# One wide causal selection pair per quarter of the heads instead of one pair per half quarter

## The chip, the cores and the metric

The kernel runs on one core of one Trainium2 chip. The metric is the device time of one execution, in microseconds (us). Before the change three runs gave 763.42, 766.09 and 768.42 us, a median of 766.09 us. All inputs and outputs are float32.

## What is computed

The model is a chain of two layers, each an attention and a mixture of experts with a residual and a norm behind it. The input is 8 sequences of 256 tokens with 128 features, and attention has 16 heads of 8 features. The first layer's attention looks only at log-spaced offsets. The second layer has two causal attentions over all 256 keys, one over normalised line coordinates and one over a latent projection, and these two are what the change touches:

```python
# first causal attention ("lines")
logits = einsum('bhtc,bhsc->bhts', q, Jk) * 6 ** -0.5
logits = where(causal[None, None], logits, -inf)
attn = softmax(logits, axis=-1)
o = einsum('bhts,bhsd->bhtd', attn, v)
# second causal attention ("latent")
scores = einsum('bqhd,bkhd->bhqk', q, k) / sqrt(8)
scores = where(tril(ones((S, S))), scores, -1e9)
out = einsum('bhqk,bkhd->bqhd', softmax(scores, axis=-1), v)
```

## The kernel before

The whole batch stays in SBUF. Each engine has its own program, written as lists of steps that `pipelined` runs over the 8 sequences, each step with an offset that says how many sequences ahead it works. There is no planner: the order within an engine is the order of these lists, and engines meet only at semaphores. The first layer and its experts take some 310 us of the span, then come the line attention (about 318 to 428 us of the span), the latent attention (about 448 to 640 us) and the last experts.

In both causal attentions the 16 heads of a sequence are worked in four quarters r = 0 to 3 of four heads each, and the four heads of a quarter sit in four groups g of the partition rows of the packed queries and keys. For one quarter:

- TensorE, `key_scores` (L1624, and L1629 in the latent attention), writes scores transposed, keys on partitions and queries along the row, into four PSUM banks, one for each group. The keys 0 to 127 meet all 256 queries, the keys 128 to 255 only the queries 128 to 255, so a bank holds 384 columns: column blocks 0 and 2 of 128 are the ones that the diagonal crosses, block 1 is fully allowed. The banks are filled in two pairs, and each pair raises `s_ready`.
- ScalarE, `probabilities` (L705), takes the exponential of a pair of banks into `probs` (128 x 768 at a time) and raises `exp_done`. There are two of these for a quarter, 128 in all. `probs` has two buffers, used by quarters of even and odd r.
- GpSimd (POOL), `causal` (L532), zeroes what lies above the diagonal in blocks 0 and 2 of all four groups, and raises `masked`.
- TensorE, `attend_ones` in the line attention (L1656) and `attend` in the latent one (L1644), waits for `masked` of the whole quarter and multiplies with the values.

GpSimd has other steps between the four `causal` steps of a sequence. In the line attention its list is: `mask_v` (L522), causal 0, `line_products` (L541), causal 1, causal 2, `ln_scale` (L468), causal 3, `copy_x` (L511). In the latent attention: `mask_v`, causal 0, causal 1, `keep_sum` (L580), `ln_scale`, causal 2, causal 3, `low_weights_of` (L570), `low_hidden` (L497). TensorE's list of the line attention is key_scores 0, line_project (L1572), turn_heads (L1668), key_scores 1, attend 0, turn_divided (L1675), turn_lines, line_output (L1680), key_scores 2, turn_sum (L1382), attend 1, key_scores 3, pack 0 to 3 (L1605), attend 2, turn_rows (L1391), attend 3. VectorE waits for `ln_scale` before it writes the normed rows (L951, L955), which turn_rows turns; before that it computes the line products of a later sequence (L1122, L1129) and after it their norms (L1134 to L1160). ScalarE moves the divided heads out in `features_out` (L728), which stands behind the two exponentials of quarter 1.

Of the kernel before, what the change touches and what calls it, by code (L numbers as in the profile page):

```python
# [12 lines left out]
ALU = mybir.AluOpType  # L13
# [3 lines left out]
P = 128  # L17
# [144 lines left out]
def wait_apart(eng, always, *waits):  # L162


    for _, value in waits:
        eng.compute_val(value)
    eng.wait_ge(*always)
    for s, v in waits:
        eng.wait_ge(s, v)
# [19 lines left out]
def build(nc, d_x, d_wa, d_w1, d_w2, d_cols, d_rows, d_b2, d_wl, d_watt, d_wkv, d_w3, d_w4, d_const, const_at, d_out):  # L189
    with ExitStack() as ctx:  # L190
        places = {}

        def sb(name, shape, dt=F32):
            places[name] = -(-nc.sbuf_base // 32) * 32
            return ctx.enter_context(nc.sbuf_tensor(name, shape, dt))
# [98 lines left out]
        probs = sb("probs", [P, 2, 4, 3 * P])  # L294
# [29 lines left out]
        def sems(names):  # L324
            return [sem(n) for n in names.split()]
# [3 lines left out]
        loaded, selected, setup, finished = sems("loaded selected setup finished")  # L329
# [19 lines left out]
        s_ready, exp_done, masked, av_done, inv_ready, on_ready, ht_ready, attention_loaded, attention_setup = sems(  # L349
            "s_ready exp_done masked av_done inv_ready on_ready ht_ready attention_loaded attention_setup")  # L350
# [69 lines left out]
        def _(pool):  # L420
# [104 lines left out]

            def causal(b, r, att=0):
                n = att * B + b
                for pair in range(2):
                    wait_apart(pool, (setup, 1), (exp_done, 8 * n + 2 * r + pair + 3))
                    for k in (0, 2):  # L530
                        blocks = probs[:, r % 2, 2 * pair:2 * pair + 2, k * P:(k + 1) * P]
                        last = pool.affine_select(out=blocks, in_=blocks, compare_op=ALU.is_ge, fill=0.0, base=0,  # L532
                                                  pattern=[[0, 2], [1, P]], channel_multiplier=-1)
                last.then_inc(masked, 1)

            def line_products(b):
# [11 lines left out]
            for b in range(B - 4, B - 2):  # L548
# [9 lines left out]
            ln_scale(B - 1, 1)  # L558

            pipelined(pool, [(mask_v, 1), (bind(causal, 0), 1), (line_products, 3), (bind(causal, 1), 1),  # L560
                             (bind(causal, 2), 1), (of_layer(ln_scale, 2), 0), (bind(causal, 3), 1), (copy_x, 4)], skip=3)


# [13 lines left out]
            def keep_sum(b):  # L577
                pool.wait_ge(z_ready, 3 * B + b + 1)

                pool.tensor_tensor(xt[:, tokens(b)], xt[:, tokens(b)], zt[:, :], ALU.add).then_inc(xt_ready, 1)  # L580

            pipelined(pool, [(of_layer(mask_v, 1), 1)] + [(lambda b: causal(b, 0, 1), 1), (lambda b: causal(b, 1, 1), 1),
                             (keep_sum, 0), (of_layer(ln_scale, 3), 0), (lambda b: causal(b, 2, 1), 1),
                             (lambda b: causal(b, 3, 1), 1), (low_weights_of, 1), (low_hidden, 0)])
# [1300 lines left out]
```

## Time and profile before

| | us |
|---|---|
| median of three runs (lowest, highest) | 766.09 (763.42, 768.42) |
| the profiled execution | 766.49 |
| its span in the trace | 764.7 |
| TensorE busy / weight loads busy | 678.3 / 497.6 |
| VectorE busy | 504.1 |
| ScalarE busy | 375.3 |
| GpSimd busy | 259.7 |
| all selections of L532, 256 of them | 102.4 |
| all exponentials of L705, 128 of them | 97.5 |

TensorE's granted clock has a mean of 0.96 of full speed. The profiled execution lies 0.4 us above the median, and 1.8 us of it lie outside the span. A row of instructions in the trace reads: start in the span (us), length (us), engine, line of the kernel, operation, tile written from tile read, shape, how many were merged into the row, and in brackets the idle time before it and what ended it. Instructions of one engine overlap at their ends, so a merged row is shorter than the count times the length of one.

### The profile page before, as it was taken

Reading aid. Unit: us, or ns where it says so; the run is one execution under the profiler, and the core shown is the slowest. Engines: PE = TensorE matmul, PEld = TensorE weight load, DVE = VectorE, ACT = ScalarE, POOL = GpSimd, SP = SyncE. Lnnn points to the kernel's source line nnn. Section 1 sums busy time; section 2 is a strip of 40 time slices with the busy share of each in tenths; the row PEclk is TensorE's granted clock in tenths of the full one; section 3 lists DMA queues with packets and bytes.
Section 4 is the critical chain, followed back from the end, with each engine's and each line's share of the span. In section 5 each row is a group of like instructions: output and inputs, shape, how many; then the busy total and the mean of one; then the engine's idle time right before and its main releaser. Section 6 shows DMA issues by size and latency. Waiting matters only on the chain.

```text
span 764.7 us, 14959 instructions
## 1 busy us (share of the span) xinstructions
PE 678.3 (89%) x5242; PEld 497.6 (65%) x5242; DVE 504.1 (66%) x1154; ACT 375.3 (49%) x608; POOL 259.7 (34%) x507
## 2 busy tenths in 40 slices
PE   7999999887899998778888879989998988889994
PEld 5788878666677776456565546655565555667773
DVE  3476776576578888668873436544554575778986
ACT  1212220633776765367777443444444435666662
POOL 6543541713000001577775223452434253000001
PEclk8999999989999999999999779999999999999998
DMA  8600000000000001400000000000000000000000
GB/s 305 247 1 1 0 0 1 0 1 1 1 1 0 1 1 54 167 1 3 0 0 2 2 0 2 2 3 0 0 0 0 1 2 1 1 0 15 14 8 22
DMA packets 6226, 16.44 MB, mean 22 GB/s; under 512 B 1360, under 2 KB 4256, under 8 KB 5024
## 3 DMA queue, kind: packets, MB, share of 16 engines
q1 hardware_dynamic: 4736, 7.98, 3.0%
q0 software_dynamic: 1440, 7.80, 2.8%
q8 instruction: 31, 0.51, 0.3%
q14 instruction: 19, 0.16, 0.1%
HBM read 14.80 MB, written 1.05 MB: 21 GB/s over the span
## 4 chain that ended last, share of the span: by engine, by line
PE 48%; issue 22%; DVE 19%; ACT 6%; POOL 4%; DVEq 0%; ACTq 0%; POOLq 0%; DMA 0%; SPq 0%
PE psum L1331 4%; PE psum L1644 3%; ACT probs L705 3%; PE psum L1747 2%; DVE head_max L1223 2%; PE psum L1624 2%; PE psum L1495 2%; PE psum L1496 2%; PE psum L1497 2%; PE psum L1367 2%; PE psum L1512 2%; PE psum L1656 2%; PE psum L1750 2%; PE psum L1514 2%; POOL probs L532 2%
## 5 line engine op out<-in xcount | busy, mean ns | idle before, releaser
L468 POOL TENSOR_TENSOR rstd<-var,half 128x2 f32<-128x2 f32 (+1 forms) x40 | 30.6, 764 | 314.3 <-DVE var L933 274.2
L532 POOL TENSOR_SCALAR_AFFINE_SELECT probs<-probs 128x256 f32<-128x256 f32 x256 | 102.4, 435 | 59.8 <-ACT probs L705 59.2
L705 ACT ACTIVATE probs<-psum 128x768 f32<-128x768 f32 x128 | 97.5, 812 | 18.7 <-PE psum L1629 12.5
L1081 DVE TENSOR_TENSOR h_gated<-h_act,psum 128x1024 f32<-128x1024 f32 x64 | 78.0, 1219 | 26.8 <-ACT h_act L673 18.0
L1088 DVE TENSOR_TENSOR h_lo<-h_gated,h_hi 128x1024 fp32r<-128x1024 f32 x64 | 78.0, 1219 | 0.6 <-ACT h_hi L682 0.4
L682 ACT ACTIVATE h_hi<-h_gated 128x1024 fp32r<-128x1024 f32 x64 | 68.0, 1063 | 20.4 <-PE psum L1514 16.8
L717 ACT ACTIVATE packs<-psum 128x512 fp32r<-128x512 f32 x64 | 36.7, 606 | 76.3 <-PE psum L1606 76.2
L1222 DVE TENSOR_REDUCE head_max<-psum 128x2 f32<-128x256 f32 x64 | 26.9, 421 | 63.8 <-PE psum L1750 63.8
L1512 PE MATMUL psum<-h_hi,down_hi 128*128 128x512 f32 x128 | 51.6, 403 | 3.7 <-DVE h_lo L1088 3.6
L457 POOL TENSOR_TENSOR prod<-qt,kt 128x256 f32<-128x256 f32 (+8 forms) x68 | 46.3, 717 | 22.0 <-PE psum L1331 13.9
L1495 PE MATMUL psum<-x_hi,up_hi 128*128 128x512 f32 x128 | 50.5, 394 | 0.0
L1513 PE MATMUL psum<-h_lo,down_hi 128*128 128x512 f32 x128 | 50.3, 393 | 0.0
L1514 PE MATMUL psum<-h_hi,down_lo 128*128 128x512 f32 x128 | 50.3, 393 | 0.0
L1497 PE MATMUL psum<-x_hi,up_lo 128*128 128x512 f32 x128 | 50.2, 392 | 0.0
L673 ACT ACTIVATE h_act<-psum,cols 128x512 f32<-128x512 f32 x64 | 40.6, 689 | 11.5 <-PE psum L1497 11.5
L1367 PE MATMUL psum<-yt,wa 128*128 128x256 f32 x160 | 44.2, 401 | 0.5 <-DVE yt L889 0.5
L1223 DVE TENSOR_REDUCE head_max<-psum 128x2 f32<-128x512 f32 x64 | 43.6, 681 | 0.0
L1624 PE MATMUL psum<-packs 32*128 32x128 f32 (+1 forms) x512 | 39.4, 305 | 3.8 <-DVE head_max L1223 1.8
L820 ACT ACTIVATE h_act<-psum 128x1024 f32<-128x1024 f32 x32 | 32.8, 1026 | 16.8 <-PE psum L1497 16.8
L1605 PE MATMUL psum<-qk_hi,rep 128*128 128x256 f32 x128 | 38.7, 329 | 2.6 <-ACT packs L717 1.8
L1624 PEld LDWEIGHTS psum<-packs 32*128 32x128 f32 x512 | 27.8, 188 | 19.7 <-issue 12.8
L1644 PE MATMUL psum<-probs,v_masked 128*32 128x128 f32 (+1 forms) x512 | 37.8, 359 | 0.0
(273 smaller groups left out, 1571.4 us busy)
## 6 DMA issues: line engine op xcount, KB each, us to landing
rep<-d_const POOLq DMA_DIRECT2D x1, 2048.0 KB, 13.1
up_hi<-d_w POOLq DMA_DIRECT2D x2, 1024.0 KB, 12.0
down_hi<-d_w POOLq DMA_DIRECT2D x2, 1024.0 KB, 14.0
w_up<-d_w SPq DMA_DIRECT2D x1, 1280.0 KB, 9.6
w_down<-d_w SPq DMA_DIRECT2D x1, 1280.0 KB, 14.1
w_up<-d_w SPq DMA_DIRECT2D x1, 1024.0 KB, 4.7
w_down<-d_w SPq DMA_DIRECT2D x1, 1024.0 KB, 7.1
d_out<-xn SPq DMA_DIRECT2D x8, 128.0 KB, 1.8
```

What stands on the lines that cost most here:

```text
L532: last = pool.affine_select(out=blocks, in_=blocks, compare_op=ALU.is_ge, fill=0.0, base=0, pattern=[[0, 2], [1, P]], channel_multiplier=-1)
L682: act.activation(h_hi[:, u % 2, :, :], h_gated[:, u % 2, :, :], ACT.Copy).then_inc(h_hi_ready, 1)
L705: act.activation(probs[:, r % 2, 2 * pair:2 * pair + 2, :], psum[:, 2 + 2 * pair:4 + 2 * pair, 0:3 * P], ACT.Exp, scale=(LINE_SCALE, SCALE ...
L1081: dve.tensor_tensor(h_gated[:, u % 2, :, :], h_act[:, u % 2, :, :], bank[2 + u % 2][:, None, :].to_broadcast([P, HC, W]), ALU.mult).then_i ...
L1088: dve.tensor_tensor(h_lo[:, u % 2, :, :], h_gated[:, u % 2, :, :], h_hi[:, u % 2, :, :].bitcast(F32), ALU.subtract).then_inc(h_lo_ready, 1)
L1367: last = pe.matmul(ps_o[:, 0:L], wa[:, 3, :], yt[:, o, :], start=(o == 0), stop=(o == NW - 1))
L1495: pe.matmul(out, w, hi, start=True, stop=False)
L1497: last = pe.matmul(out, w_rest, hi, start=False, stop=True)
L1512: pe.matmul(ps_o, w, h_hi[:, u % 2, c, :], start=(layer == 1 and u == 0 and c == 0), stop=False)
L1514: last = pe.matmul(ps_o, w_rest, h_hi[:, u % 2, c, :], start=False, stop=(u == E - 1 and c == HC - 1))
L1624: last = pe.matmul(bank[2 + g][:, c0:c0 + L - t0], k[:, (c0 // L) * P:(c0 // L + 1) * P], q[:, t0:], start=(t0 == 0), stop=not att, skip_g ...
L1644: last = pe.matmul(out[32 * g:32 * g + 32, t0:L], v, p, start=(r == 0 and t == 0), stop=(r == 3 and t == 1))
```

## The change

The step `causal` waits once for a quarter, for the exponential of the second pair (the counter value of `pair = 1` in the old code, 8n + 2r + 1 + 3), and then issues two selections that each cover all four groups, one for column block 0 and one for block 2. Before, it waited for each pair and issued two selections of two groups each. The elements that are selected, the place of the step in GpSimd's lists and the one increment of `masked` for a quarter stay as they were.

```diff
             def causal(b, r, att=0):
                 n = att * B + b
-                for pair in range(2):
-                    wait_apart(pool, (setup, 1), (exp_done, 8 * n + 2 * r + pair + 3))
-                    for k in (0, 2):
-                        blocks = probs[:, r % 2, 2 * pair:2 * pair + 2, k * P:(k + 1) * P]
-                        last = pool.affine_select(out=blocks, in_=blocks, compare_op=ALU.is_ge, fill=0.0, base=0,
-                                                  pattern=[[0, 2], [1, P]], channel_multiplier=-1)
+                wait_apart(pool, (setup, 1), (exp_done, 8 * n + 2 * r + 4))
+                for k in (0, 2):
+                    blocks = probs[:, r % 2, :, k * P:(k + 1) * P]
+                    last = pool.affine_select(out=blocks, in_=blocks, compare_op=ALU.is_ge, fill=0.0, base=0,
+                                              pattern=[[0, 4], [1, P]], channel_multiplier=-1)
                 last.then_inc(masked, 1)
```

## Rows read from the trace of the kernel before

**Rows 1.** The page: shares of the chain; groups (count, busy us, mean ns, idle before).
```profile
PE 48%; issue 22%; DVE 19%; ACT 6%; POOL 4%; DVEq 0%; ACTq 0%; POOLq 0%; DMA 0%; SPq 0%
...
L532 POOL TENSOR_SCALAR_AFFINE_SELECT probs<-probs 128x256 f32<-128x256 f32 x256 | 102.4, 435 | 59.8 <-ACT probs L705 59.2
L705 ACT ACTIVATE probs<-psum 128x768 f32<-128x768 f32 x128 | 97.5, 812 | 18.7 <-PE psum L1629 12.5
```

**Rows 2.** Line 532 in the line attention: min/median/max ns, who waited (us, times).
```profile
L532 POOL TENSOR_SCALAR_AFFINE_SELECT probs<-probs x128: 401/409/858, 317.8 to 426.0; 128x256 f32<-128x256 f32 x128
...
  PEld psum L1656: 10.3, 15
  PE psum L1656: 7.3, 14
```

**Rows 3.** Line 532 in the latent attention, who waited.
```profile
  PEld psum L1644: 0.5, 2
```

**Rows 4.** Timeline of GpSimd and ScalarE, one sequence of the line attention.
```profile
362.19 1.80 POOL L532 TENSOR_SCALAR_AFFINE_SELECT probs<-probs 128x256 f32<-128x256 f32 x4 [0.59 <-ACT probs L705]
...
365.53 1.58 POOL L532 TENSOR_SCALAR_AFFINE_SELECT probs<-probs 128x256 f32<-128x256 f32 x4
...
367.96 1.89 POOL L532 TENSOR_SCALAR_AFFINE_SELECT probs<-probs 128x256 f32<-128x256 f32 x4 [0.85 <-ACT probs L705]
...
370.72 1.52 ACT L705 ACTIVATE probs<-psum 128x768 f32<-128x768 f32 x2
...
371.67 1.80 POOL L532 TENSOR_SCALAR_AFFINE_SELECT probs<-probs 128x256 f32<-128x256 f32 x4 [0.85 <-ACT probs L705]
```

**Rows 5.** Timeline of TensorE, same stretch.
```profile
364.05 0.86 PE L1656 MATMUL psum<-probs,v_ones 128*32 128x256 f32 x16 [0.20 <-POOL probs L532]
...
364.83 0.44 PE L1675 MATMUL psum<-ident,o_rows 128*128 128x128 f32 x2
...
367.68 0.86 PE L1656 MATMUL psum<-probs,v_ones 128*32 128x256 f32 x16
...
371.62 0.86 PE L1656 MATMUL psum<-probs,v_ones 128*32 128x256 f32 x16
```

**Rows 6.** The chain of waits, same stretch (start us, us, what).
```profile
365.38 0.39 ACT ot L728
...
373.07 0.41 POOL probs L532
...
373.53 0.86 PE psum L1656 x16
```

**Rows 7.** GpSimd copies by shape, and two selections (timeline).
```profile
L522 POOL COPY v_masked<-v_rows 128x128 f32 x12 | 3.2, 294 | 35.5 <-PE psum L1644 35.5
...
L511 POOL COPY xs<-xt 128x256 f32 x3 | 1.2, 397 | 0.0
...
371.67 0.77 POOL L532 TENSOR_SCALAR_AFFINE_SELECT probs<-probs 128x256 f32<-128x256 f32 x2 [0.85 <-ACT probs L705]
```

**Rows 8.** Timeline: the other two selections of that quarter, VectorE beside them.
```profile
372.39 1.08 POOL L532 TENSOR_SCALAR_AFFINE_SELECT probs<-probs 128x256 f32<-128x256 f32 x2
...
372.14 0.70 DVE L1134 TENSOR_TENSOR line_sq_<-line_a 128x384 f32<-128x384 f32 x1
```

**Rows 9.** Timeline: quarter 1 of the last sequence, line attention.
```profile
419.69 1.49 POOL L532 TENSOR_SCALAR_AFFINE_SELECT probs<-probs 128x256 f32<-128x256 f32 x4 [1.39 <-ACT probs L705]
...
421.24 0.86 PE L1656 MATMUL psum<-probs,v_ones 128*32 128x256 f32 x16
```

**Rows 10.** Timeline of the latent attention: quarter 0 of sequence 2, quarter 2 of sequence 0.
```profile
500.10 1.50 POOL L532 TENSOR_SCALAR_AFFINE_SELECT probs<-probs 128x256 f32<-128x256 f32 x4 [1.67 <-ACT probs L705]
...
502.32 0.66 PE L1644 MATMUL psum<-probs,v_masked 128*32 128x256 f32 x8
...
458.07 1.49 POOL L532 TENSOR_SCALAR_AFFINE_SELECT probs<-probs 128x256 f32<-128x256 f32 x4 [3.90 <-ACT probs L705]
...
459.59 0.66 PE L1644 MATMUL psum<-probs,v_masked 128*32 128x256 f32 x8
```

## The prediction

> **What bounds the kernel.** I read the page first. TensorE is busy for 678.3 of 764.7 us and carries about half of the chain of waits; GpSimd is busy for a third of the span and carries 4% of the chain. The 256 selections are 102.4 us of its work [rows 1]. By shares alone, halving their number looks free. So the second view is line 532 by attention: who waited for it. In the line attention TensorE's multiplications with the values stood waiting for the selections in 14 or 15 of 32 quarters (matmuls 7.3 us, weight loads ahead of them 10.3 us) [rows 2]. In the latent attention it was twice in 32, for 0.5 us [rows 3]. The change is therefore decided in the line attention, by what lies between a quarter's second exponential and its attend.
>
> The third view, the timeline of one sequence there (a period of about 13.7 us), shows which quarters are exposed. The selections of quarter 0 end at 363.99 and its attend starts at 364.05; those of quarter 3 end at 373.47, its attend starts at 373.53: 0.06 us, no slack. Quarter 1 ends at 367.11 and its attend starts at 367.68, a slack of 0.57; quarter 2 ends at 369.85, attend at 371.62, a slack of 1.77 [rows 4, 5]. Quarter 3 stands on the chain itself: its last selection, then its attend at 373.53 [rows 6]. Quarter 0 is on it by a detour: behind its attend TensorE turns the divided heads (364.83 to 365.27), and ScalarE moves them out at 365.38, a piece of the chain; subtracting some 0.06 for the signal, that leaves 0.05 of slack [rows 5, 6].
>
> **The change, part by part.** Removed: two selections of a quarter and one wait, 128 selections in all. Removed also is the head start: before, the selections of the first pair ran beside the second exponential. Nothing is moved between queues, and no DMA is touched.
>
> The duration of a 128x512 selection is in no row, so it is bounded. One 128x256 selection takes 409 ns [rows 2]; two in a row take 0.77 us, so the next starts 0.36 us after the one before [rows 7]. The nearest rows for a slope are GpSimd's copies: 128 elements 294 ns, 256 elements 397 ns, thus 0.80 ns an element and some 190 ns fixed [rows 7]. The 256 copy and the 256 selection cost nearly the same, so I take the same slope: 409 + 256 x 0.80 = 614 ns, and 0.36 + 0.21 = 0.57 us from one start to the next. The lower bound is no growth, 409 ns. The upper bound is growth in proportion to the spacing: 0.72 us from start to start, 0.77 us long. The Trainium skill, "GPSIMD Engine Reference", section "Performance pitfalls for Q7 kernels", gives 2.03 cycles an element for a compare-and-select body and 1.03 when unrolled by two. An estimate from that page at 1.2 GHz is 433 ns or 220 ns for 256 more elements; the first is more than the whole 0.36 us spacing seen here, so the trace fits the second.
>
> Now the path. Two exponentials take 1.52 us and one 0.81 to 0.82 [rows 1, 4], so in quarter 3 the first ends at 371.54 and the second at 372.24; the first selection starts at 371.67, 0.13 after its exponential [rows 4]. In an undisturbed quarter (quarter 1 of the last sequence) the four selections end at 421.18, which is 1.49 + 0.13 after the first exponential and so 0.92 after the second [rows 9]. After the change the quarter needs, from the second exponential, 0.13 + 0.57 + 0.61 = 1.31 us. **Loss on an exposed quarter: 1.31 - 0.92 = 0.39, say 0.40 us.** With the bounds: 0.13 + 0.36 + 0.41 = 0.90, no loss, or 0.13 + 0.72 + 0.77 = 1.62, a loss of 0.70.
>
> VectorE disturbs some quarters. In quarter 3 the last two selections take 1.08 us where an undisturbed pair takes 0.77, beside a VectorE operation from 372.14 to 372.84 [rows 7, 8]. One such stall of about 0.3 us falls into a quarter before, and I let one fall into it after. The stall then cancels in the difference.
>
> The sum over the line attention, from the selection ends against the attend starts of each quarter (the patterns are those of rows 4, 5 and 9):
> - Sequences 2 to 5, the steady ones: quarters 0 and 3 exposed, 2 x 0.40 less the 0.05 of slack, 0.75 x 4 = 3.0 us.
> - Sequence 6, the same two: 0.8 us. Sequence 7: quarters 0, 1 and 2 exposed, 1.2 us, one of them in [rows 9].
> - Sequence 1: quarter 0 exposed, 0.4; in quarter 3 a stall had already held the selections back, 0.1.
> - Sequence 0: quarter 1 found GpSimd late with all four selections behind the second exponential; there two wide ones are shorter, (0.57 + 0.61) against (3 x 0.36 + 0.41) = -0.3. Quarter 3: 0.1.
> - Quarters 1 and 2 of the steady sequences cost nothing: the cover is TensorE's transposes and packs, whose slack of 0.57 and 1.77 holds 0.40. If that cover went, each would add 0.4.
>
> Together 5.3 us. As a check, 14 waits x 0.40 = 5.6 [rows 2].
>
> What queues behind the later selections on GpSimd: `line_products` starts 0.4 later behind quarter 0, and quarter 1 behind it gives 0.3 back, inside its 0.57. `ln_scale` behind quarter 2 comes 0.4 later, and VectorE's normed rows with it; they are turned before attend 3, which is late by more itself. `copy_x` behind quarter 3 feeds the next sequence's projection well after. All this moves with the 0.75 and adds nothing of its own.
>
> In the latent attention quarter 0 ends at 501.60 and its attend starts at 502.32, slack 0.72; quarter 3 has several us, and quarter 2 follows `ln_scale` late, with all four selections behind the exponentials, where the change saves 0.3 that nobody waits for. Quarter 2 of sequence 0 is exposed (459.56 against 459.59) [rows 10]; with quarter 0 of the last sequence, the two waits of [rows 3], I count 0.3 + 0.2 = 0.5 us.
>
> Sum: 5.3 + 0.5 = +5.8 us on the profiled execution's 766.49, so 772.3. That execution lies 0.4 over the median of the runs shown, so the forecast for a median is **772 us**, 0.8% slower.
>
> **Rivals.**
> - *The wide selection grows in proportion.* 0.70 a quarter, 15 exposed quarters, 10.5 us, and with 0.3 more in the latent attention about 777 us. [...] Against: it costs what a plain copy of its size costs. The skill page above has this rule in its first figure: by it alone a quarter would lose 0.87 and the time be near 779. Chance 0.13.
> - *The longer selections stall VectorE.* Each read of `probs` now lasts half as long again, and VectorE's operations on two SBUF tiles, which feed the lines and the divided heads of quarter 0, wait behind it. If each of the 16 quarters 0 and 3 adds another stall of 0.3, that is 4.8 us, 777 us. It decides once VectorE is later than the 0.3 us it is ahead of the turn at 364.83. The Trainium skill, "SBUF — State Buffer", tells of such a pair as an exclusive lock held for the whole instruction, the later one blocked; rows 8 agree in that the selections were longer by the overlap. Chance 0.12.
> - *Not slower: GpSimd's fixed cost rules.* If the cost of a selection is mostly per instruction, the pair after the second exponential costs what the pair there cost before (0.90 against 0.92), and quarter 1 of the first sequence and each stall hit twice before give 0.3 to 0.7 back. It decides where a 128x512 selection is under about 430 ns. The time would be 765.5 us. Something like it also comes out if the loop regains the 0.4 in waits that I took as rigid. For it: 22% of the chain is issue time. Against: the two copy sizes. Chance 0.20.
> - *It doesn't do what it says* (the four-group pattern is split into more instructions and the time stays): 766 us, chance 0.02. *Faster by over 1%*: no quarter saves over 0.4 us, and most savings fall where nobody waits; chance 0.03.
> - The forecast's own case, 769 to 775.5 us: chance 0.50.
>
> **The numbers.** A measurement of this kernel tells about 1% from no change, 7.7 us: slower begins at 773.8. Of my own case some 0.14 lies above that, and the two slow rivals bring it to 0.36 with part of their spread; faster is 0.03; the rest, 0.61, is within 1%. The range is 766.5 to 778.5: it takes in the upper bound of the selection (777) and leaves out most of the not-slower case below and little above.
>
> **What would show it.** In the changed trace line 532 has 128 selections of 128x512 at about 610 ns and busy near 80 us; in an exposed quarter the attend starts 1.37 us after the second exponential ends; the period of the line attention is 14.4 to 14.5 us for 13.7, and the latent attention keeps its period of about 26 us. A selection near 770 ns proves the first rival. VectorE operations beside selections over 0.3 us longer than now prove the second. A period of 13.7 with selections of 610 ns would mean that quarters 0 and 3 were not rigid, and the path through the divided heads is where I would have erred.

## The result and the profile after

The changed kernel took 776.62 us (median of four runs, 773.95 to 779.07), the kernel before 767.25 with its fourth run. That fourth run, 780.39 us, is over 1.5% above the fastest, and such slow runs are left out of every ratio and fit below, so the ratio compares 776.62 with 766.09. It is 1.0138, with a 95% interval of 1.0073 to 1.0204: slower, by 10.6 us or between 5.6 and 15.7. The forecast was 772 us, 5.8 us slower, with a range of 766.5 to 778.5. The time lies in the range and the sign is right, but the loss was nearly twice the forecast, and the interval only just reaches down to 5.8. The rest of this document is mostly about the other half.

The page after, busy times and the selections' group:

```profile
PE 687.7 (88%) x5242; PEld 502.3 (65%) x5242; DVE 506.0 (65%) x1154; ACT 376.0 (48%) x608; POOL 241.3 (31%) x379
...
L531 POOL TENSOR_SCALAR_AFFINE_SELECT probs<-probs 128x512 f32<-128x512 f32 x128 | 83.2, 674 | 91.2 <-ACT probs L704 91.2
```

GpSimd has 128 instructions and 18 us of work less than before (259.7), and the kernel is slower: its idle time in front of the selections has grown from 59.8 [rows 1] to 91.2 us. All lines below the edit are one lower than before. The view of line 531, all 64 quarters, lengths as min/median/max and then who waited (us, times):

```profile
L531 POOL TENSOR_SCALAR_AFFINE_SELECT probs<-probs x128: 628/635/1056, 319.8 to 649.3; 128x512 f32<-128x512 f32 x128
...
  PE psum L1655: 11.0, 17
```

A wide selection takes 635 ns where 614 was forecast. Matmuls of the line attention wait for masks 17 times for 11.0 us, before 14 times for 7.3 [rows 2]. The timeline of one sequence after, quarter 0 and then quarter 3:

```profile
366.16 1.53 POOL L531 TENSOR_SCALAR_AFFINE_SELECT probs<-probs 128x512 f32<-128x512 f32 x2 [1.30 <-ACT probs L704]
...
367.74 0.86 PE L1655 MATMUL psum<-probs,v_ones 128*32 128x256 f32 x16 [0.64 <-POOL probs L531]
...
374.40 1.52 ACT L704 ACTIVATE probs<-psum 128x768 f32<-128x768 f32 x2
...
376.06 1.54 POOL L531 TENSOR_SCALAR_AFFINE_SELECT probs<-probs 128x512 f32<-128x512 f32 x2 [1.09 <-ACT probs L704]
...
377.65 0.86 PE L1655 MATMUL psum<-probs,v_ones 128*32 128x256 f32 x16 [0.56 <-POOL probs L531]
```

Quarter 3's exponentials end at 375.93 (374.40 + 1.52), the masks at 377.60: 1.67 us. Before, the same distance was 1.24 (373.47 - 372.24, [rows 4]). (Distances are taken before rounding, so sums of the rows can be 0.01 off.) In quarter 0 it is 1.66 for 1.23. The period of a steady sequence is 14.55 us for 13.70, and 14.55 - 13.70 = 0.85 is, to 0.01, the 0.43 of quarter 0 and the 0.43 of quarter 3.

Now the same by stretches (length us, busy time and instructions of PE, PEld, DVE, ACT, POOL, granted clock, DMA share, GB/s): five sequences of the line attention, from attend 3 of sequence 1 to that of sequence 6; from the last attend there to the first of the latent attention; the latent attention's first sequence. First before:

```profile
346.14:414.18 68.04, 60.29 (x682) 40.83 (x682) 51.50 (x157) 52.50 (x89) 49.80 (x111) 1.00 0.00 1
427.00:453.40 26.40, 21.26 (x128) 14.27 (x127) 12.19 (x33) 8.50 (x17) 3.69 (x9) 0.65 0.00 1
453.40:477.52 24.12, 22.06 (x256) 14.11 (x255) 11.48 (x23) 9.48 (x16) 7.20 (x19) 0.96 0.01 2
```

and after:

```profile
348.56:420.77 72.21, 60.55 (x683) 40.76 (x683) 54.07 (x159) 53.36 (x90) 43.94 (x71) 1.00 0.00 1
434.18:462.04 27.86, 22.46 (x128) 14.67 (x127) 12.19 (x33) 8.50 (x17) 2.72 (x6) 0.62 0.00 1
462.04:488.14 26.10, 24.02 (x256) 14.84 (x255) 11.52 (x23) 9.57 (x17) 6.79 (x12) 0.88 0.01 2
```

The first stretch gives 4.2 us away at a full clock: waiting for masks. The other two give away 1.5 and 2.0 us, and no matmul waits for a mask there, before or after; what differs is the clock, 0.62 for 0.65 and 0.88 for 0.96. The 12.6 us between the two profiled spans split so: 2.3 before the first attend, where no instruction is changed and the trace has 6.8 us more at the half clock (1.2 GHz for 2.4); 4.9 in the line attention, from its first attend to its last; 1.5 between the attentions; 2.8 in the latent attention, first attend to last; 1.1 behind it, with 3.0 us more at the half clock. So two theories were to be told apart: **A**, the masks of the exposed quarters are the whole effect, and the clock a matter of the single run; **B**, the change also costs clock.

### The profile page after: what moved, and what is told of

Same layout as the page of the kernel before. It is cut to its first block, busy times and chain, and to the rows that moved or that the text cites. A ratio compares the mean times of both kernels' runs of the same rounds, so it can differ in the third digit from the quotient of the medians.

```text
span 777.2 us, 14731 instructions
## 1 busy us (share of the span) xinstructions
PE 687.7 (88%) x5242; PEld 502.3 (65%) x5242; DVE 506.0 (65%) x1154; ACT 376.0 (48%) x608; POOL 241.3 (31%) x379
## 4 chain that ended last, share of the span: by engine, by line
PE 47%; issue 22%; DVE 18%; ACT 7%; POOL 4%; DVEq 0%; ACTq 0%; POOLq 0%; DMA 0%; SPq 0%
PE psum L1330 4%; ACT probs L704 3%; PE psum L1643 3%; PE psum L1746 3%; PE psum L1655 2%; DVE head_max L1222 2%; POOL probs L531 2%; PE psum L1494 2%; PE psum L1496 2%; PE psum L1495 2%; PE psum L1366 2%; PE psum L1511 2%; PE psum L1749 2%; PE psum L1623 2%; PE psum L1513 2%
## 5 line engine op out<-in xcount | busy, mean ns | idle before, releaser
L531 POOL TENSOR_SCALAR_AFFINE_SELECT probs<-probs 128x512 f32<-128x512 f32 x128 | 83.2, 674 | 91.2 <-ACT probs L704 91.2
L672 ACT ACTIVATE h_act<-psum,cols 128x512 f32<-128x512 f32 x64 | 40.5, 687 | 12.6 <-PE psum L1496 12.6
L1643 PE MATMUL psum<-probs,v_masked 128*32 128x128 f32 (+1 forms) x512 | 39.7, 375 | 0.7 <-POOL probs L531 0.7
## 6 DMA issues: line engine op xcount, KB each, us to landing
rep<-d_const POOLq DMA_DIRECT2D x1, 2048.0 KB, 12.4
```

The costliest lines, as they stand in the source:

```text
L1643: last = pe.matmul(out[32 * g:32 * g + 32, t0:L], v, p, start=(r == 0 and t == 0), stop=(r == 3 and t == 1))
```

## The experiments

All ratios are to runs of the kernel before on the same chip. A profile comes with one execution only, but every timed run has its span and its mean granted clock, and since the clock has two levels, 2 x (1 - clock) x span is the time that a run spent at the half clock. Over 67 runs of the kernel before a straight line through these pairs is span = 744.2 + 0.35 x half-clock time (which was 52 to 80 us there, mean 64.7). So I give for each kernel also its **span at no half clock**: mean of span - 0.35 x half-clock time (0.349 before rounding), minus 744.2. This is worked out, not measured. Its standard error is 0.2 to 0.5 us (1.1 for e8), but the four groups of runs of the kernel before lie 0.6 us below to 0.4 above the line themselves, so a difference under 1 us tells little; and kernels over 80 us lie a little outside what the line was fitted to.

| kernel | median us | ratio (95%) | half-clock us | less the clock | five sequences, profiled us |
|---|---|---|---|---|---|
| before | 766 to 769 | 1 | 64.7 | 0 | 68.0 |
| after, first runs | 776.62 | 1.0138 (1.0073, 1.0204) | 72.9 | +5.2 | 72.2 |
| e1 after, again | 777.56 | 1.0131 (1.0080, 1.0182) | 71.7 | +6.7 | 72.2 |
| e2 line only | 779.93 | 1.0158 (1.0108, 1.0209) | 80.7 | +5.9 | 73.2, 3.4 at half clock |
| e3 latent only | 768.97 | 1.0003 (0.9969, 1.0037) | 64.6 | +0.3 | 68.0 |
| e4 late four | 776.93 | 1.0116 (1.0065, 1.0167) | 60.5 | +10.2 | 75.7, 3.4 at half clock |
| e5 covered quarters | 770.80 | 1.0023 (0.9986, 1.0059) | 68.3 | +0.4 | 69.3, 3.4 at half clock |
| e6 exposed quarters | 778.30 | 1.0126 (1.0068, 1.0184) | 81.6 | +4.5 | 70.8 |
| e7 pair blocks | 768.58 | 0.9983 (0.9947, 1.0019) | 68.9 | -1.6 | 67.3 |
| e8 one wide | 781.65 | 1.0143 (1.0082, 1.0205) | 81.0 | +6.2 | 76.3, 6.8 at half clock |
| e9 pair, reordered | 781.57 | 1.0176 (1.0141, 1.0212) | 87.6 | +4.6 | 81.3, 27 at half clock |
| e10 before, reordered | 781.48 | 1.0179 (1.0137, 1.0220) | 83.9 | +6.1 | 76.2, 14 at half clock |
| e11 small in 0 and 2 | 769.69 | 1.0006 (0.9971, 1.0042) | 72.3 | -1.7 | 66.9 |
| e12 small in 0 | 767.85 | 0.9993 (0.9958, 1.0027) | 70.2 | -2.5 | 67.7, 3.4 at half clock |

### e1, e2, e3: again, and each attention alone

e1 is the changed kernel. e2 and e3 put the changed step ahead of the old one under a condition, `att == 0` in e2 and `att == 1` in e3:

```diff
+                if att == 0:
+                    wait_apart(pool, (setup, 1), (exp_done, 8 * n + 2 * r + 4))
+                    for k in (0, 2):
+                        blocks = probs[:, r % 2, :, k * P:(k + 1) * P]
...
+                                                  pattern=[[0, 4], [1, P]], channel_multiplier=-1)
+                    last.then_inc(masked, 1)
+                    return
                 for pair in range(2):
                     wait_apart(pool, (setup, 1), (exp_done, 8 * n + 2 * r + pair + 3))
```

> The changed kernel as it is, timed again. Theory A (path): the loss is the 0.43 us by which the masks of quarters 0 and 3 of the line attention end later, +5.2 us there (the profile after: 14.55 us a sequence for 13.70), and what lay beyond it in the first profile (+7 us, much of it in stretches at the half clock) was partly chance: the median is 5 to 8 us above the kernel before. Theory B (clock): the later masks also cost TensorE its granted clock behind the line attention: 10 to 12 us above, with the stretch between the two attentions longer at the half clock again.

> Wide selections in the line attention alone, the latent attention as before. Theory A: all of the loss is here: +5.2 us inside the line attention, period 14.55 us, and the whole time within 1 us of the changed kernel. Theory B: the same line attention, and the clock stretch behind it as long as in the changed kernel, +10 us. A theory that the latent attention lost as much (quarter 0 of its sequences had a slack of only 0.40 us in two of them): this kernel is 3 us or more faster than the changed one.

> Wide selections in the latent attention alone, the line attention as before. Theory A: its period stays near 26.1 us on average, the masks have 0.7 us of slack or several, and the time is 0 to 1 us above the kernel before. Theory B gives the same unless the clock is lost here, then +2 to +5 us.

e1 repeats the first result, 8.5 us above its neighbours of before; its profile gives 5.4 us away in the line attention and only 0.1 before it, so the 2.3 us there in the first profile belonged to that one execution. The loss is in the line attention: e2 has all of it (ratio 1.0158), e3 none (1.0003). But e2 was to be within 1 us of the changed kernel, and its median is 2.4 us above that of e1; its 12 us over the kernel before lie nearer theory B's +10 than theory A, with 80.7 us at the half clock for e1's 71.7. The rival that the latent attention lost as much falls. Without the clock e2 and e3 are +5.9 and +0.3, together the +5.2 and +6.7 of the whole change. The latent attention's first sequence took 26.1 us in the profiles of after, e1 and e2 and 24.2 in that of e3, whose masks there are the wide ones, so the latent masks don't make those 2 us. Those 2 us looked like theory B's: late masks in the line attention, and a lower clock behind it. The later runs take that back. The same stretch took 24.4 us in e4, whose masks are the latest of all, and 26.3, 26.2 and 26.0 in e5, e11 and e12, whose line attention is no slower than before. It is a matter of the clock (6.2 us at the half clock in after, 6.4 in e5, 1.9 in before, 1.7 in e4), and in this stretch it does not follow the masks.

### e4: the late wait without the wide selection

```diff
+                wait_apart(pool, (setup, 1), (exp_done, 8 * n + 2 * r + 4))
                 for pair in range(2):
-                    wait_apart(pool, (setup, 1), (exp_done, 8 * n + 2 * r + pair + 3))
                     for k in (0, 2):
                         blocks = probs[:, r % 2, 2 * pair:2 * pair + 2, k * P:(k + 1) * P]
```

> The four selections of 128x256 as before, but all behind one wait for the second exponential: the wait of the change without its wide selections. Theory A: the mask ends 0.13 + 3 x 0.36 + 0.41 = 1.62 us after the second exponential, 0.70 later than before and 0.27 later than in the changed kernel, in about 13 exposed quarters: +9 us in the line attention (period about 15.1 us), 3.5 us slower than the changed kernel. If instead the width of the selection is the harm (VectorE shut out for longer), this kernel is no slower than the changed one.

Quarter 0 of a steady sequence:

```profile
364.69 1.51 ACT L705 ACTIVATE probs<-psum 128x768 f32<-128x768 f32 x2
...
366.32 1.85 POOL L532 TENSOR_SCALAR_AFFINE_SELECT probs<-probs 128x256 f32<-128x256 f32 x4 [1.22 <-ACT probs L705]
...
368.23 0.86 PE L1656 MATMUL psum<-probs,v_ones 128*32 128x256 f32 x16 [0.93 <-POOL probs L532]
```

The masks end 1.98 us after the second exponential, 0.75 later than before, and 1.93 in quarter 3, 0.69 later. The period is 15.14 us, 1.44 over the one before: again the sum of the two to 0.01 us. Without the clock the kernel is 10.2 us slower, as theory A's +9 had it. The expectation that it is 3.5 us slower than the changed kernel failed in the timed runs (776.93 for 777.56), because this kernel spent 60.5 us at the half clock and the changed one 72. In the loop the order is as expected (15.14 us a sequence for 14.55). The head start is therefore what the change gives away: the wait alone costs more than the wait and the wide selections together.

### e5, e6: quarters with slack, quarters without

The edit is that of e2 and e3 with other conditions. e5:

```diff
+                if att == 1 or r in (1, 2):
```

and e6:

```diff
+                if att == 0 and r in (0, 3):
```

> Wide selections in quarters 1 and 2 of the line attention and in the whole latent attention, that is in all quarters that had slack; quarters 0 and 3 of the line attention as before. Theory A (path): the steady sequences keep their period, 68.0 us for five of them, and the time is that of the kernel before, within 1.5 us; only the last sequence, where quarters 1 and 2 are exposed, loses 0.4 to 0.8 us. A theory by which GpSimd's longer instructions shut out VectorE wherever they stand: the period grows here too, by 0.2 us or more.

> The reverse: wide selections in quarters 0 and 3 of the line attention alone. Theory A: the whole of the loss inside the loop, 72.2 us for the five steady sequences (period 14.5 us), and the whole time near that of the wide line attention, 8 to 11 us above the kernel before. If the loss were shared among all quarters: about half of it.

e5 leaves the period at 13.71 us and the time at 1.0023, as theory A had it, but not because nothing moved. Quarter 0's masks, four small selections as before, end 0.91 us after the second exponential there and not 1.23: VectorE no longer stands in their way. The period doesn't fall by this 0.32, because TensorE now waits a little for the divided heads instead (one sequence of e5; us, times, longest):

```profile
PE psum L1683 <- DVE o_rows L1193: 0.2, 1, 0.2
```

The chain of waits of e5 runs from quarter 2's wide selections over rstd and VectorE's Newton steps to those heads. So the wide selections of the covered quarters lengthen nothing, but VectorE's chain, with those selections in it, is then as long as the period, and e5 alone doesn't show that slack hides them wholly. e6 has the loss (1.0126), but its period is 14.20 and not 14.5. The timeline says why:

```profile
365.17 1.30 POOL L532 TENSOR_SCALAR_AFFINE_SELECT probs<-probs 128x512 f32<-128x512 f32 x2 [1.26 <-ACT probs L713]
...
366.52 0.86 PE L1664 MATMUL psum<-probs,v_ones 128*32 128x256 f32 x16 [0.40 <-POOL probs L532]
```

The pair takes 1.30 us here and 1.53 in the changed kernel. The masks end 1.43 and 1.54 us after the second exponential in quarters 0 and 3, 0.20 and 0.31 later than before, and 0.50 is what the period grew. In e6 VectorE's two-input operations do not meet the selections of quarters 0 and 3 for as long as they do in the kernel before and in the changed one. So the wide selections of quarters 1 and 2, which don't lengthen the period alone, cost 0.35 us a sequence in company: they shift VectorE so that it runs into those of quarters 0 and 3.

### e7, e8: the head start kept, and one selection for all

Both pad a group's row in `probs` from three blocks to four, so that the diagonal blocks, 0 and 2 of each group, have one stride and a single selection covers those of a pair (e7) or of all four groups (e8). The exponential still writes the first three blocks. To make room, `v_masked` takes the place of a buffer of the sorting stage, `sel_off`. e7:

```diff
-        v_masked = sb("v_masked", [P, TILES, 4 * (P + DH)])
+        v_masked = sb_over("v_masked", [P, TILES, 4 * (P + DH)], F32, "sel_off")
-        probs = sb("probs", [P, 2, 4, 3 * P])
+        probs = sb("probs", [P, 2, 4, 4 * P])
...
+                every = probs[:, r % 2, :, :].rearrange("p g (h x) -> p (g h) x", h=2)[:, :, 0:P]
                 for pair in range(2):
                     wait_apart(pool, (setup, 1), (exp_done, 8 * n + 2 * r + pair + 3))
-                    for k in (0, 2):
-                        blocks = probs[:, r % 2, 2 * pair:2 * pair + 2, k * P:(k + 1) * P]
...
+                    blocks = every[:, 4 * pair:4 * pair + 4, :]
+                    last = pool.affine_select(out=blocks, in_=blocks, compare_op=ALU.is_ge, fill=0.0, base=0,
+                                              pattern=[[0, 4], [1, P]], channel_multiplier=-1)
```

e8 has this in place of the loop over pairs:

```diff
+                wait_apart(pool, (setup, 1), (exp_done, 8 * n + 2 * r + 4))
+                last = pool.affine_select(out=every, in_=every, compare_op=ALU.is_ge, fill=0.0, base=0,
+                                          pattern=[[0, 8], [1, P]], channel_multiplier=-1)
```

> One selection of 128x512 for each pair, over both of its diagonal blocks, behind that pair's own exponential: half the selections, like the change, but with the head start kept. For this a group's row in probs is padded from 3 to 4 blocks of 128, so that the diagonal blocks stand at one stride, and v_masked moves into the place of sel_off, which is free by then. Theory A: the mask ends 0.13 + 0.63 = 0.77 us after the second exponential for 0.92 before and 1.35 in the changed kernel; the period falls by up to 2 x 0.15 us and more where a VectorE stall goes, to 13.1 to 13.5 us, and the time is 1 to 4 us below the kernel before. A theory by which the width of the selection is the harm: the period is at or over 13.7 us.

> One selection of 128x1024 for the whole quarter behind the second exponential, with the padded probs. At 226 ns for 256 more elements (409 to 635) it takes 635 + 452 = 1.09 us, so the mask ends 1.22 us after the second exponential, 0.13 before that of the changed kernel and 0.30 after that of the kernel before. Theory A: period 14.2 to 14.3 us, five sequences 71.0 us, the time between the two kernels, 6 to 8 us above the one before. VectorE would be shut out for a whole 1 us: if that is the harm, this one is the slowest.

e7's masks end 0.77 us after the second exponential in quarter 0 and 0.97 in quarter 3, 0.46 and 0.27 earlier than before. But the period fell by only 0.1 us, to 13.60, and the ratio is 0.9983 with 1 in the interval. A second chain is nearly as long as the masks'. The timeline of VectorE in e7, an operation of a Newton step (the next one takes 0.67 us):

```profile
363.63 0.64 DVE L1151 SCALAR_TENSOR_TENSOR line_t<-line_t,line_ss 128x64 f32<-128x64 f32 x1
```

And who waited in e7 over one sequence (us in total, times, longest):

```profile
PEld psum L1675 <- DVE o_rows L1185: 0.7, 1, 0.7
```

The chain of waits of e7 runs over rstd on GpSimd, the norms and Newton steps on VectorE and the divided heads (L1185), for which TensorE now waits. Operations of the Newton steps that take 0.23 us elsewhere take 0.64 and 0.67 beside the selections (363.56 to 364.90).

e8 was to fall between the two kernels, and its period is the longest of the three: 15.11 us. Its whole time can't be told from the changed kernel's (ratios 1.0143 and 1.0131, and +6.2 less the clock for +5.2 and +6.7). Its masks are earlier than those of the changed kernel, 1.25 and 1.22 us after the second exponential, so theory A gives about the period of the kernel before. VectorE beside a selection of 128x1024, and who waited over one sequence:

```profile
362.94 0.99 DVE L1149 SCALAR_TENSOR_TENSOR line_t<-line_t,line_ss 128x64 f32<-128x64 f32 x1
...
373.65 1.09 POOL L530 TENSOR_SCALAR_AFFINE_SELECT probs<-probs 128x1024 f32<-128x1024 f32 x1 [1.19 <-ACT probs L703]
...
373.78 1.36 DVE L1132 TENSOR_TENSOR line_sq_<-line_a 128x384 f32<-128x384 f32 x1
...
PE psum L1673 <- DVE o_rows L1183: 1.4, 1, 1.4
```

The square, 0.55 us undisturbed, takes 1.36, and an operation of a Newton step 0.99: VectorE stands until the selection has ended. TensorE waits 1.4 us for the divided heads, where the changed kernel has no such wait; the period is 1.41 over the one before. So VectorE's chain is the bound. So theory A alone doesn't explain all kernels. The loop is as long as the longer of two chains, that of the masks and that of VectorE, and wide selections lengthen both. The Trainium skill, "SBUF — State Buffer", section "Who interferes with whom", says that a VectorE instruction with two SBUF inputs and a GpSimd instruction that reads SBUF exclude each other for a whole instruction; these rows agree.

### e9, e10: VectorE's order

The last Newton step and `line_unit` move to an earlier place in the list of VectorE's steps. e9 is e7 with this, e10 the kernel before with this:

```diff
-            newton(1, 2)
-            line_unit(1)
...
-            pipelined(dve, [(divide_rows, 0), (v_out_rows, 3), (line_terms, 3), (of_layer(residual, 2), 0), (low_parts, 2),
+            pipelined(dve, [(divide_rows, 0), (bind(newton, 2), 2), (line_unit, 2), (v_out_rows, 3), (line_terms, 3),
+                            (of_layer(residual, 2), 0), (low_parts, 2),
...
-                            (bind(newton, 0), 3), (bind(newton, 1), 3), (bind(newton, 2), 3), (line_unit, 3)], skip=2, leave=2)
+                            (bind(newton, 0), 3), (bind(newton, 1), 3)], skip=2, leave=2)
```

> The pair_blocks kernel, and on VectorE the last Newton step and line_unit of a sequence moved behind the divided heads of the sequence before (divide_rows) instead of ahead of them. In pair_blocks the chain of the loop runs over GpSimd's rstd, VectorE's norms and Newton steps, and the divided heads that TensorE waits for (0.4 us, 13.6 us a sequence). Theory A with that second chain: taken apart, the period falls to 13.2 to 13.4 us, five sequences to 66 to 67 us, and at the same clock the time is 3 to 5 us below the kernel before. If the masks were still the bound or the lines of the next sequence become it, the period stays at 13.5 to 13.6.

> The kernel before with that reordering of VectorE alone, selections as before. Theory A: the masks of quarters 0 and 3 bound the loop there (0.05 us from mask to attend), so freeing VectorE gives little: period 13.4 to 13.7 us, the gain only what the Newton steps no longer take from quarter 0's selections, 0 to 1.5 us in all. If VectorE's chain were the bound in the kernel before too, it gains as much as the two changes together.

Both failed, and badly: periods of 17.0 us in e9 and 14.9 to 16.7 in e10. The lines of the next sequence became the bound. Who waited in e9 over two sequences (us in total, times, longest):

```profile
PE psum L1584 <- DVE lines L1160: 5.6, 3, 1.9
```

One sequence of e9 as a stretch, with the columns of the stretches above:

```profile
352.90:369.90 17.00, 14.77 (x139) 9.88 (x139) 11.69 (x34) 10.70 (x18) 9.02 (x15) 0.80 0.01 1
```

TensorE now stands 1.9 us for `lines` ahead of turn_lines, and its clock falls in each sequence: 6.8 of 17 us are at the half clock, where the five sequences of the kernels before and after have none. Of the 3.4 us by which the period passes e7's, TensorE's busy time has 2.4 (14.8 us for 12.4 in e7's sequence, the same work at a lower clock), and its idle time 1.0 (2.2 for 1.2).

### e11, e12: small selections where VectorE meets them

Both are e7 with the two selections of 128x256 for each pair put back in some quarters of the line attention: 0 and 2 in e11, quarter 0 alone in e12 (`small = att == 0 and r == 0`).

```diff
+                small = att == 0 and r in (0, 2)
                 for pair in range(2):
                     wait_apart(pool, (setup, 1), (exp_done, 8 * n + 2 * r + pair + 3))
-                    blocks = every[:, 4 * pair:4 * pair + 4, :]
...
+                    for k in ((0, 2) if small else (0,)):
+                        blocks = every[:, 4 * pair:4 * pair + 4, :]
+                        if small:
+                            blocks = probs[:, r % 2, 2 * pair:2 * pair + 2, k * P:(k + 1) * P]
...
```

> The pair_blocks kernel (one 128x512 selection for each pair), but quarters 0 and 2 of the line attention with the four 128x256 selections of the kernel before. Theory: in pair_blocks the loop is bound by VectorE's chain, whose Newton steps stand 0.65 us instead of 0.23 beside quarter 0's wide selections and whose variance and rstd stand 0.65 and 1.25 us beside quarter 2's. With the small ones there this chain is shorter by 0.5 to 1 us, while quarter 3 keeps its 0.27 us: period 13.2 to 13.5 us for 13.60, and 1 to 3 us less than pair_blocks at the same clock. If VectorE's stalls beside selections are not what binds pair_blocks, the period stays at 13.6 or returns to 13.7.

> The same with the four small selections in quarter 0 of the line attention alone. Theory: half of the VectorE stalls go, those of the Newton steps: the period lies between that of the last kernel and pair_blocks, 13.3 to 13.6 us.

The period is 13.42 us in both. The masks of quarter 0 end 1.23 us after the second exponential, as before, those of quarter 3 0.97: 0.27 earlier, and 13.70 - 0.27 = 13.43. So the small selections in quarter 0 took VectorE off the chain, and the period then follows the masks again; those in quarter 2 gave nothing more, against my guess of two halves. An operation of a Newton step beside quarter 0 is 0.35 us in e11 for 0.64 in e7. Less the clock e12 is 2.5 us faster than the kernel before, but the timed ratio, 0.9993 (0.9958 to 1.0027), shows no difference: it spent 5.5 us more at the half clock.

## Why the prediction was right or wrong

- **Which quarters are exposed**: right for the steady sequences. The period grew by the delays of quarters 0 and 3 to 0.01 us in the changed kernel, e4 and e6. e5 fits with the others being covered, with the reserve made there. The 0.05 us of slack in quarter 0 was not there.
- **The loss on one**: 0.40 forecast, 0.43 measured. The selection is 635 ns for 614, the start-to-start 0.585 for 0.57 (e8's 1092 ns is 635 + 457, so the slope is 0.88 to 0.89 ns an element for 0.80). The copies were a good row.
- **The stall that cancels**: it did, 0.31 before and after, but by luck. e6 shows 0.1 and 0.2 in its place.
- **The line attention's 5.3 us**: 4.9 and 5.4 us in two profiles, but partly by errors that cancel. In the first profile the four steady sequences give 3.4 us away for the 3.0 forecast, sequence 6 0.8 as forecast, and the last one only 0.6 for 1.2: its quarter 0 is late by 0.15 and not 0.40, and in quarters 1 and 2, late by 0.43, the second exponential ends sooner after the attend before it, by 0.16 and 0.28, and gives that back. The latent attention's 0.5: e3 has +0.3 less the clock.
- **The sum of 5.8**: less the clock, +5.2 and +6.7 in two groups of runs, 6.1 over all ten. The mechanism was right. The median itself, 776.62, lies above the 769 to 775.5 us of the forecast's own case and next to the 777 of its two slow rivals; it is the loop and the selection's length that speak for the own case, not the time.
- **The step that failed** is one that the sum didn't have: TensorE's clock. The prediction let everything outside the exposed quarters stand as it was ("the latent attention keeps its period"). The ten runs of the changed kernel spent 72 us at the half clock for 64.7, and 7.5 x 0.35 = 2.6 us. With 6.1 this makes the 8.7 by which the mean span is longer. The first profile gives 2.0 us away in the latent attention's first sequence. But nine of the fourteen profiles have such a sequence of 26 us, and three of those kernels (e5, e11, e12) are not slower than before, so the clock's share is not shown to come from the late masks. The Trainium skill, "TensorE: Matmul & The Clock Gate", section "Terms", prices throttled time at about one half of it; the 0.35 of these runs is less, and fits a chain of which TensorE is a good part (48%, [rows 1]) but not the whole.
- **The rivals.** Growth in proportion (0.77 us) falls with 635 ns. (Where the forecast lets 256 more elements cost 433 ns it has a loss of 0.87 a quarter; by its own sum that is 0.13 + 0.79 + 0.84 less 0.92, or 0.85.) Not slower falls with the ratio. VectorE's stall is real, but at 128x512 it adds only the 0.35 us between e6 and the changed kernel; it decides at 128x1024. It was priced at 4.8 us, and all of it that is seen is 0.35 x 5, or 1.8 us, already inside the 6.1. In [rows 8] the pair of selections is 0.31 us longer, not longer by the whole overlap of 0.45 (372.39 to 372.84) as the forecast read it.

What stays open is whether the change causes the 7.5 us more at the half clock at all (standard error 2.5). Kernels that lost nothing have 64.6 (e3), 68.3 (e5), 68.9 (e7), 70.2 (e12) and 72.3 us (e11), beside 64.7 for before; so e11 has as much as the changed kernel without any late mask. And e4, whose masks are the latest, had the least, 60.5. Against that stand e2 and e6: with the late masks of the line attention alone they had 80.7 and 81.6 us, 16 and 17 more than their neighbours of before (standard errors 3.2 and 3.7), and the other kernels with a longer loop, e8 to e10, had 81 to 88. So a link between a longer loop and the clock is not excluded, and e4 is the one exception. What the clock followed, the placement of work in time, a shift by a fraction of a sequence, or the run itself, one profile for each kernel can't tell; several profiles of e2, e4 and the kernel before would. Theory A is shown for the 4.9 to 5.4 us of the line attention; its 6.1 us for the whole are worked out with the fitted line. Theory B's part of the rest is neither shown nor ruled out.

## What to carry to other kernels

Fewer, wider instructions on an engine that is off the critical path by its shares can still lose: what counts is the part that runs after its last input has come. Two instructions with a head start each beat one pair that waits for both. Look at each place in the loop on its own, price what remains behind the last input, and ask what a longer instruction shuts out on the engine that shares its reads. And where TensorE's clock moves between runs, compare spans at the same clock before a per cent is explained.

## What the runs showed of the hardware

- GpSimd's affine_select on 128 partitions of float32 takes 409 (before), 635 (after) and 1092 ns (e8) for 256, 512 and 1024 elements: 0.88 to 0.89 ns an element and some 185 ns fixed, near a copy (294 and 397 ns for 128 and 256, [rows 7]).
- VectorE operations with two SBUF inputs stand for the rest of a selection: a 128x64 step went from 0.23 to 0.99 us beside the 1.1 us selection of e8, and a wide selection beside a 128x384 VectorE product from 0.63 to 0.95 (after). A VectorE operation with one SBUF input of 128x2 (`var`) stood too: 0.17 us alone, 0.65 beside a selection in e7, 1.11 in e8.
- 1 us at the half clock goes with 0.35 us of span in 67 runs of the kernel before. With a wait of 1.9 us in each sequence (e9) TensorE had a mean of 0.80 of its clock there; with waits of 0.6 us twice in a sequence it kept 1.00 through the five sequences of the changed kernel, twice, and had 3.4 of 73 us at the half clock in e2.
